# Routing of the second half moved into VectorE's expert program, and two more edits in the memory layer, in a decoder kernel

## The edit

The second half's routing leaves the attentions' block and the mixer's block and becomes the first thing of VectorE's program in the expert block, ahead of its tiles. TensorE gives the counts in the expert block before its step 0, that is behind the transposes of tiles 0 to 2 and the up projections of tiles 0 and 1, and reads expert numbers only once a new semaphore `placed` stands; so does ScalarE. The counts are read straight from PSUM but for one copy that is kept. Gates are computed ahead of the tile numbers. In the products two of three idle matmuls of a tile go, and VectorE's `low` waits for the key and query projection alone (`kq_projected`). In the recurrence the product buffer is doubled, so that GpSimd's multiply no longer waits for its own last sum; and in the steps with few sums (t = 1 to 8 and 54 to 62) `past` is weighed at the end of the step before, and the new lengths and the quadratic form come ahead of other work.

```diff
@@ -615,8 +615,6 @@
             both_ways(pe, step, 4, 6)
-            pe.wait_ge(summed, 2 * NT)
-            f.count_tokens(pe, back, 1)
@@ -684,7 +682,6 @@
             both_ways(act, step, 4, 6)
-            f.exponentials(act, 1)
@@ -774,7 +771,6 @@
             pull(64)
-            f.route(dve, back, 1)
@@ -839,7 +835,7 @@
             sem(n) for n in ("exp_asked", "exp_ready", "selected", "counted", "counts_read"))
-        self.routed, self.chain = sem("routed"), sem("chain")
+        self.routed, self.chain, self.placed = sem("routed"), sem("chain"), sem("placed")
         self.scattered, self.stored = scattered, stored
@@ -948,11 +944,10 @@
             pass
-        self.keep_counts(dve, counts, h)
-        for _ in self.place(dve, h):
+        for _ in self.place(dve, h, counts):
             pass
-    def place(self, dve, h):
+    def place(self, dve, h, counts=None):
@@ -961,12 +956,23 @@
-        dve.wait_ge(self.counts_read, h + 1)
-        src, stride, spare = "total", 1, ["even", "odd"]
+        if counts is None:
+            dve.wait_ge(self.counts_read, h + 1)
+            total, ranks = full("total"), full("equal")
+        else:
+            dve.wait_ge(self.counted, h + 1)
+            total, ranks = (counts[:, n * 256:(n + 1) * 256].rearrange("p (t e) -> p t e", e=E_N) for n in range(2))
+        now_at, src, stride, spare = total, "total", 1, ["even", "odd"]
         while stride < HALF:
             dst = spare[0]
-            dve.tensor_copy(big[dst][:, 0:stride, :], big[src][:, 0:stride, :])
-            yield from link(tt(big[dst][:, stride:, :], big[src][:, stride:, :], big[src][:, :HALF - stride, :], ALU.add))
+            dve.tensor_copy(big[dst][:, 0:stride, :], now_at[:, 0:stride, :])
+            if stride == 1 and counts is not None:
+                dve.tensor_copy(full("total"), total).then_inc(self.chain, 1)
+                self.links[0] += 1
+                dve.wait_ge(self.chain, self.links[0])
+            later, sooner = (full("total"), total) if stride == 1 and counts is not None else (now_at, now_at)
+            yield from link(tt(big[dst][:, stride:, :], later[:, stride:, :], sooner[:, :HALF - stride, :], ALU.add))
+            now_at = full(dst)
             src, stride, spare = dst, 2 * stride, spare[::-1]
@@ -982,23 +988,25 @@
         yield from link(tt(full("pos"), big[src][:, :, :], full("total"), ALU.subtract))
-        yield from link(tt(full("pos"), full("pos"), full("equal"), ALU.add))
+        yield from link(tt(full("pos"), full("pos"), ranks, ALU.add))
         yield from link(tt(full("pos"), full("pos"), rows(self.base[:, :]), ALU.add))
...
-        yield from link(tt(self.passed[:, :, :], self.tile_no[:, :].unsqueeze(2).to_broadcast([1, T // 2, E_N]),
-                self.ends[now][0:1, :].unsqueeze(1).to_broadcast([1, T // 2, E_N]), ALU.is_ge))
-        yield from link(red(self.expert_f[:, 0, :], self.passed[:, :, :], AX, ALU.add))
-        yield from link(ts(self.expert_f[:, 1, :], self.expert_f[:, 0, :], float(E_N - 1), None, ALU.min))
-        yield from link(dve.tensor_copy(self.expert_of[:, h * (T // 2):(h + 1) * (T // 2)], self.expert_f[:, 1, :]))
         if self.top2:
...
             tt(self.gate[:, 1, mine], small["e2"][:, :], self.gate[:, 0, mine], ALU.mult).then_inc(self.gated, 1)
+
+        yield from link(tt(self.passed[:, :, :], self.tile_no[:, :].unsqueeze(2).to_broadcast([1, T // 2, E_N]),
+                self.ends[now][0:1, :].unsqueeze(1).to_broadcast([1, T // 2, E_N]), ALU.is_ge))
+        yield from link(red(self.expert_f[:, 0, :], self.passed[:, :, :], AX, ALU.add))
+        yield from link(ts(self.expert_f[:, 1, :], self.expert_f[:, 0, :], float(E_N - 1), None, ALU.min))
+        dve.tensor_copy(self.expert_of[:, h * (T // 2):(h + 1) * (T // 2)], self.expert_f[:, 1, :]).then_inc(self.placed, 1)
+        yield
@@ -1054,6 +1062,7 @@
         xt_ps, up_ps, y_ps = ([ps(f"{n}{i}", [P, 512]) for i in range(2)] for n in ("xt", "up", "y"))
+        counts = ps("counts", [P, 512])
         loaded = [sem(f"x_loaded{i}") for i in range(2)]
@@ -1135,6 +1144,7 @@
             pool.tensor_scalar(spare[:, :], spare[:, :], float(K * B * S + 1), None, ALU.add).then_inc(numbered, 1)
+            pool.wait_ge(f.routed, 2)
             for n in range(K * HALF):
@@ -1153,6 +1163,9 @@
             def step(i):
+                if i.static and i.c == 0:
+                    f.count_tokens(pe, counts, 1)
+                    pe.wait_ge(f.placed, 2)
                 e_now = look(i)[0]
@@ -1199,6 +1212,10 @@
             def step(i):
+                if i.static and i.c == 0:
+                    if top2:
+                        f.exponentials(act, 1)
+                    act.wait_ge(f.placed, 2)
                 e_ahead = look(i)[1]
@@ -1223,6 +1240,8 @@
                         norm(2 * u + (part - 4) // 2, (0, 1) if part % 2 == 0 else (2, 3))
+            if not top2:
+                f.exponentials(act, 1)
             half_way(act, step, 3, 0, kind, MID)
@@ -1330,6 +1349,8 @@
                         shifts(2 * u - 1)
+            f.route(dve, counts, 1)
+            dve.wait_ge(f.placed, 2)
             dve.wait_ge(numbered, 2)
@@ -1397,7 +1418,7 @@
         batch_v = rows_out.rearrange("(g b t) r -> g b (t r)", b=8, t=S)
-        passed_pe = sem("passed_pe")
+        passed_pe, kq_projected = sem("passed_pe"), sem("kq_projected")
         kind = Eights
@@ -1481,17 +1502,15 @@
                         pe.wait_ge(v_copied, t.count(less=1))
-                    nc.tensor.matmul(p_ps[:, 0:2 * F], xt[:, s2, :], w_all[:, 0:2 * F], start=True, stop=True)
+                    nc.tensor.matmul(p_ps[:, 0:2 * F], xt[:, s2, :], w_all[:, 0:2 * F], start=True, stop=True).then_inc(kq_projected, 1)
                     nc.tensor.matmul(vt_ps[:, P:P + D], xt[:, s2, :], w_all[:, 2 * F:], start=True, stop=True)
                     nc.tensor.matmul(vt_ps[:, 0:P], w_all[:, 2 * F:], xt[:, s2, :], start=True, stop=True).then_inc(proj_ready, 1)
-                spin()
                 t = i
...
                     nc.tensor.transpose(q_ps[:, 0:P], q_bd[:, t.slot(2), :, :], k["ident"][:, :]).then_inc(q_turned, 1)
-                spin()
                 t = i
@@ -1606,7 +1625,7 @@
                 if t.exists():
-                    dve.wait_ge(proj_ready, t.count())
+                    dve.wait_ge(kq_projected, t.count())
                     if t.after(2):
@@ -1633,7 +1652,7 @@
         by_sum, by_value = (tables[:, at:at + S * (S + 1)].rearrange("p (t s) -> p t s", s=S + 1) for at in (0, S * (S + 1)))
-        prod = sb("prod", [P, S * S // 4 + S])
+        prod = sb("prod", [P, 2, S * S // 2])
         parts = sb("parts", [P, 2, S * S // 8 + S])
@@ -1673,17 +1692,16 @@
                 half, rest = t // 2 + 1, S - 2 - t
-                pr = prod[:, 0:rest * 2 * half].rearrange("p (a b) -> p a b", b=2 * half)
+                pr = prod[:, t % 2, 0:rest * 2 * half].rearrange("p (a b) -> p a b", b=2 * half)
+                some = rest
                 pool.wait_ge(weights_ready, t + 1)
-                if t:
-                    pool.wait_ge(sums_ready, t)
+                if t > 1:
+                    pool.wait_ge(common_ready, t - 1)
                 pool.tensor_tensor(pr, g[:, later(t), KK + 1:KK + 1 + 2 * half],
...
                 pool.wait_ge(multiplied, t + 1)
-                if t > 1:
-                    pool.wait_ge(common_ready, t - 1)
-                pool.tensor_tensor(parts[:, (t + 1) % 2, 0:rest * half].rearrange("p (a b) -> p a b", b=half), pr[:, :, 0:half], pr[:, :, half:2 * half],
-                                   ALU.add).then_inc(sums_ready, 1)
+                pool.tensor_tensor(parts[:, (t + 1) % 2, 0:some * half].rearrange("p (a b) -> p a b", b=half), pr[:, 0:some, 0:half],
+                                   pr[:, 0:some, half:2 * half], ALU.add).then_inc(sums_ready, 1)
                 for j in table_rows.get(t, ()):
@@ -1760,11 +1778,17 @@
             def add_up(t):
-                rows, half = slice(t + 1, S), (t + 1) // 2
+                half, some = (t + 1) // 2, S - 1 - t
                 dve.wait_ge(sums_ready, t)
-                dve.tensor_reduce(common[:, rows], parts[:, t % 2, 0:(S - 1 - t) * half].rearrange("p (a b) -> p a b", b=half), AX,
+                dve.tensor_reduce(common[:, t + 1:S], parts[:, t % 2, 0:some * half].rearrange("p (a b) -> p a b", b=half), AX,
                                   ALU.add).then_inc(common_ready, 1)
+            def weigh_past(t):
+                rows = slice(t + 1, S)
+                dve.wait_ge(common_ready, t)
+                return put(stt(out=past[:, rows], in0=common[:, rows], scalar=v["rho"], in1=g[:, rows, KK + t + 1], op0=ALU.mult, op1=ALU.mult))
+
+            past_ready = 0
             for t in range(S):
@@ -1779,30 +1803,47 @@
                 rest = slice(nx, S)
-                need(appended)
```

(49 more changed lines are left out.)

## The computation

```python
# layer 0: causal self attention, cross attention, then a mixture of 8 experts, top 2 of 8 by the gate
x = layernorm(x + self_attention(x)); x = layernorm(x + cross_attention(x, ctx))
topk_scores, topk_idx = top_k(x @ Wg.T, 2)                 # gates: softmax over the two
expert_out = (silu(x @ W1[e].T) * (x @ W2[e].T)) @ W3[e].T
x = layernorm(x + sum of gate * expert_out over the two)
# layer 1: a memory M that is updated token by token and normalised after each
def step(M, kv):
    surprise = norm(v_t - k_t @ M)
    M = M + eta * surprise * outer(k_t, v_t)
    return ln2(M)                                          # 64 steps, then out = (q @ M) @ Wout
x = layernorm(x + memory(x))
x = layernorm(x + mixer(x, ctx))                           # per-sequence gelu product with ctx
# and a mixture of 8 experts, top 1, with biases
probs = softmax(x @ Wr + br); idx = argmax(probs); gate = max(probs)
y = (relu(x @ W1[idx] + b1[idx]) @ W2[idx] + b2[idx]) * gate
x = layernorm(x + y)
```

## The kernel as it stood

| | us |
|---|---|
| median of three runs | 1787.13 (1786.3 to 1790.12) |
| the profiled execution | 1788.97, span in the profile 1787.2 |
| attentions' block: VectorE's last instruction (routing) ends | 670.0 |
| experts of layer 0: first tile load issued | 671.1 |
| products: first instruction | 984.9 |
| recurrence: first VectorE instruction, last | 1177.5, 1385.7 |
| mixer's block: VectorE's last instruction (routing) ends | 1577.3 |
| experts of layer 1: first tile load issued | 1579.4 |
| TensorE busy / VectorE / ScalarE / GpSimd | 1297 / 1301 / 1132 / 1123 |
| mean granted TensorE clock | 0.876 of full speed |

### Profiler output for the unedited kernel

The page is one execution under the profiler, slowest core; times in us unless marked ns, Lnnn a source line. Parts: engine busy times, 40 slices in busy tenths (PEclk is TensorE's granted clock), DMA queues, the critical chain, the costliest instruction groups (busy, mean ns, idle before and its releaser), DMA issues. The chain is left out here.

```text
span 1787.2 us, 59622 instructions
## 1 busy us (share of the span) xinstructions
PE 1297.3 (73%) x18131; PEld 1064.7 (60%) x18132; DVE 1300.8 (73%) x4685; ACT 1131.8 (63%) x3310; POOL 1123.2 (63%) x1595
## 2 busy tenths in 40 slices
PE   6999998999979938999750899900000897759990
PEld 4677776777757628999740567700000786659990
DVE  5899998899999864445635566658888688755675
ACT  4777776788858726777542455557667575536674
POOL 3877778633327867777773344357984565977663
PEclk9999999999989969999975899955555899979995
DMA  3344444422213313333535255410000454423344
GB/s 84 105 108 114 108 114 123 125 61 57 60 43 86 84 50 91 92 101 94 159 105 164 58 98 112 86 22 1 1 1 1 124 146 113 136 71 88 86 120 125
DMA packets 220579, 157.07 MB, mean 88 GB/s; under 512 B 28048, under 2 KB 204560, under 8 KB 220304
## 3 DMA queue, kind: packets, MB, share of 16 engines
q1 hardware_dynamic: 207112, 127.76, 28.0%
q0 software_dynamic: 13312, 27.49, 4.7%
HBM read 80.44 MB, written 65.14 MB: 81 GB/s over the span
## 5 line engine op out<-in xcount | busy, mean ns | idle before, releaser
L1142 POOL DMA_INDIRECT expert_outputs<-ffn_run_y_all,ffn_run_ids x224 | 218.8, 977 | 86.3 <-issue 46.9
L1172 PE MATMUL ffn_run_up_ps<-ffn_run_xt,ffn_run_w_now 128*128 128x128 f32 x1792 | 249.4, 284 | 25.5 <-ACT ffn_run_w_now L1209 13.3
L438 POOL TENSOR_TENSOR both_k_ex<-both_kt,k_pack 128x256 f32<-128x256 f32 x256 | 152.3, 615 | 179.7 <-ACT both_kt L652 179.7
L1172 PEld LDWEIGHTS ffn_run_up_ps<-ffn_run_xt,ffn_run_w_now 128*128 128x128 f32 x1792 | 225.2, 197 | 36.7 <-ACT ffn_run_xt L1208 25.9
L890 POOL DMA_INDIRECT tokens_by_expert<-ffn_x_all,ffn_dest x192 | 190.2, 991 | 53.4 <-issue 51.6
L1181 PE MATMUL ffn_run_y_ps<-ffn_weights,ffn_run_h 128*128 x1216 | 174.2, 277 | 0.7 <-DVE ffn_run_y_all L1317 0.5
L646 ACT COPY both_prob_t<-both_pt_ps_ps 128x512 f32<-128x512 f32 x256 | 137.7, 589 | 54.2 <-PE both_pt_ps_ps L581 51.6
L741 DVE TENSOR_REDUCE both_top<-both_s_ps_ps 128x16 f32<-128x1024 f32 x128 | 155.4, 1214 | 11.0 <-PE both_s_ps_ps L552 10.1
L1958 PE MATMUL mixer_m_ps<-mixer_mine,mem_state_coef 128*64 128x64 f32 x4 | 0.5, 334 | 223.5 <-DVE mixer_r L2096 223.5
L1181 PEld LDWEIGHTS ffn_run_y_ps<-ffn_weights,ffn_run_h 128*128 128x128 f32 x1216 | 155.5, 194 | 1.1 <-issue 1.1
L764 DVE TENSOR_TENSOR both_prob<-both_s_ps_ps,both_top 128x1024 f32<-128x1024 f32 x128 | 154.5, 1207 | 0.1
(11 more groups left out here) (311 smaller groups left out, 4025.0 us busy)
## 6 DMA issues: line engine op xcount, KB each, us to landing
ffn_run_x<-tokens_by_expert SPq DMA_DIRECT2D x56, 260.0 KB, 2.9
tokens_by_expert<-fill_zeros SPq DMA_DIRECT2D x32, 292.5 KB, 2.8
ffn_run_yg<-expert_outputs SPq DMA_DIRECT2D x16, 512.0 KB, 4.3
memory_rows<-products_row SPq DMA_DIRECT2D x15, 390.0 KB, 10.1
ffn_weights<-memory_rows SPq DMA_DIRECT2D x15, 390.0 KB
tokens_by_expert<-fill_zeros SPq DMA_DIRECT2D x32, 162.5 KB, 2.6
ffn_weights<-in_pack_ffn SPq DMA_DIRECT2D x16, 257.0 KB, 2.9
both_turned<-in_x_turned SPq DMA_DIRECT2D x64, 64.0 KB
```

The source lines that it names most:

```text
L438: pool.tensor_tensor(k_ex[:, t.slot(2), b, :, :], kt[:, t.slot(2), b * S:(b + 1) * S].unsqueeze(1).to_broadcast([P, 4, S]), k["head_mask4" ...
L1142: pool.indirect_dma_start(ys, bass.IndirectOffsetOnAxis(ap=ids[:, t:t + 1], axis=0), y_all[:, t, :], None)\
L1172: mm = nc.tensor.matmul(up_ps[t.slot(2)][:, c * P:(c + 1) * P], w_now[:, t.slot(2), c * P:(c + 1) * P], xt[:, t.slot(2), :], start=True, s ...
```

## Forecast, written ahead of the run

Different bounds: GpSimd's scatters and stores without slack in layer 0, TensorE's path in layer 1, a chain through VectorE in the products. 8.7 + 12 - 13 - 3 = about +4, so 1791 us, range 1776 to 1802.

## On the chip

Run time went up by 1.2%.

The changed kernel took 1811.42 us (median of four runs, 1804.27 to 1814.37) against 1788.11 us for the kernel before: ratio 1.0116, 95% interval 1.0095 to 1.0137, so slower, clear of the interval, by little over 1%. Measured once more, unaltered, on another occasion it took 1804.89 us against 1789.42 us: ratio 1.0083 (1.0065 to 1.0101). The profiled executions took 1809.73 and 1804.94 us, with spans of 1808.0 and 1803.2 us.

A forecast was written before the change was run, and what follows sets the result against it.

The forecast's parts named there:

- 20.7 us lost by the routing: Expert blocks: routing behind the block boundary delays layer 0's first scatter by 8.7 us and layer 1's first ReLU by 12.
- 16 won by products and recurrence: Products and recurrence stages: some 13 us saved over 64 tiles and 3 us saved in the recurrence.
- the gain of the products: Products: without two idle matmuls of 0.22 us each per tile, 64 tiles save some 13 us.
- 8.7 and 12 us: Layer 0's first scatter moves from 672.5 to about 681; layer 1's first ReLU from 1586.7 to about 1599.
- 3.3 us from GpSimd's last scatter to the opening: Attentions' end, layer 0: gap read at the mixer's end, so after the scatter ending at 659.1 the block opens about 662.4.
- 1.7 and about 3 us for the counts: Expert blocks: routing waits this long in layers 0 and 1, as TensorE counts only after two tiles' up projections.
- about 2.47 us: Products: tile interval once TensorE's order no longer binds, set by the chain through keys, VectorE, exponential and back.
- the 2.67 of the forecast: Products before the change: average time of a tile from one key transpose to the next, in us.
- if the clock stays at 2.4 GHz: Products: condition set on the saving of some 13 us over 64 tiles.
- Recurrence: forecast -3 us: Recurrence: in 17 of 63 steps work leaves the chain, about 0.15 us each, and GpSimd loses a wait elsewhere.
- The strongest other way: Products drop to 2.3 us a tile (-24 us), boundaries cost 3 us less: about 1777 us; chance of faster 0.30.

## Afterwards

### Why the prediction was wrong

The prediction was a small loss, +4 us (1791 us, range 1776 to 1802): 20.7 us lost by the routing, 16 won by products and recurrence. The direction was right. The step that failed is the gain of the products: 13 us were forecast, and with the routing put back they gave 5.6. The measured terms are +22.3 (routing part alone), -5.6 and -2.1 (recurrence), together +14.6; the loss was 15.5 us in one measurement and 23.3 in the first.

**Main cause.** The second half's routing stood at the end of VectorE's program in the attentions' and the mixer's block, where it ran beside GpSimd's last scatters of the first half. Behind the block boundary it begins only once GpSimd is done, and what follows it has to wait. The kernel with this part alone took 1811.07 us against 1788.79: +22.3 us; with it put back and all else changed, 1780.69 us. In layer 0 the expert block took 331 to 332 us from its opening in place of 313.9, since the first scatter comes 18.9 us after the opening in place of 1.4, and 64 scatters and 144 stores follow with no slack. Against these 18 us the block opens sooner, by 6.8 us in the first profile of the changed kernel and by 9.8 in the second, so layer 0 lost 11 us in one and 8.5 in the other (10.8 with the routing part alone). Layer 1 lost 14 us (221.8 us from opening to end with the routing part alone, 207.8 before): there GpSimd's own last scatter already held the boundary, so the block opened no sooner, and TensorE, which sets the end, stood idle while VectorE routed. I had forecast 8.7 and 12 us. That step was right in kind, and near in layer 0 and a little low in layer 1.

**Layer 1, the rest of the 14 us.** The first ReLU came 12.1 us later after the opening than before, as forecast. What I had put at nothing is what the idle time does to the clock. Between the counts (1594.7) and the first up projection behind the routing (1607.46) TensorE ran one transpose; the granted clock fell from 2.4 to 1.2 GHz at 1597.2 and rose again at 1610.9. So that tile's first eight matmuls took 2.05 us and its next eight 1.80 where the following tile's take 1.06, and the tile ended 13.7 us later after the opening than its counterpart before: 1.6 us more than it began later. Two things hold the engines there, and no run separates them: TensorE's first transpose behind the counts waits for the routing's last instruction (`ffn_expert_of`, the new `placed`), and the first ReLU for VectorE's `ffn_run_sums`, which stands behind the routing in VectorE's own program.

**The boundary.** I took 3.3 us from GpSimd's last scatter to the opening, as read at the mixer's end. There it held (3.45 us). At the attentions' end it was 6.68 us, in every profile of a kernel with the routing moved; in the kernel before, VectorE's routing hid it. What fills it was not found. It cost 3.4 us against the forecast, but the last scatter itself ended sooner than the 659.1 us before, at 657.6 in one profile of the changed kernel and 654.7 in the other. The block opened at 664.3 and 661.3 where 662.4 was forecast, and the first scatter came at 683.2 and 680.5 where the forecast had 681: the nearness of the second is in part luck.

**Counts.** I had said that VectorE would wait 1.7 and about 3 us for the counts behind two tiles' up projections. It waited 2.03 and 2.72. Asking TensorE for the counts first took 5.3 us off the routing part's 22.3, so the order on TensorE was a part of the loss and not its cause.

**Products: forecast -13 us; 5.6 us with the routing put back.** The interval, from one key transpose to the next, was forecast right for most tiles: about 2.47 us, where most took 2.42 to 2.59. What was missed is a limit outside TensorE. Each group of four tiles is stored to DRAM from a buffer of two groups, and the store takes some 10 us to land. The store and the waits for it in the changed kernel in this stage (issue: count, KB each, median us to landing; wait: engine and line, what it waited for, us in total, times, longest):

```profile
memory_rows<-products_row SPq DMA_DIRECT2D x15, 390.0 KB, 9.7
```

```profile
DVE products_row L1591 <- DMA memory_rows<-products_row: 8.7, 12, 1.3
```

Before, this wait was 0.2 us, once; with the routing put back 8.8 us, 12 times. Four tiles of 2.43 us (9.7) leave no slack for the store, so about every fourth interval is 2.7 to 3.5 us and the mean of the tiles at full clock is 2.53 where it was 2.65. This is read from the waits; no run changed the store or its buffer. With the routing put back the 63 intervals shrank from 167.1 to 159.9 us. At 2.47 us they would have taken 155.6, so 4.3 us are missing there, most of it behind the store and some 0.6 us at the half clock; another 1.1 us was never there, as the mean before was 2.65 us and not the 2.67 of the forecast; and of the 7 us won the tail gave 2 back: from the last key transpose to the recurrence 17.5 us in place of 15.5, as the last tables still had to be stored and read back.

**The clock at the start of the products.** I had written "if the clock stays at 2.4 GHz"; I had not asked when it gets there. With two of three idle matmuls gone, TensorE was granted 1.2 GHz up to 1023.8 us in one profile of the changed kernel, 27 us after the weight load of its first matmul of the stage, and for about 15 us in a second profile of the same program. With the routing put back it rose after 6.7 us but fell back for 3.4. In five profiles of kernels that keep the idle matmuls there it rose after 6.6 to 7.8 us and stayed. At 1.2 GHz a tile takes 3.7 us and not 2.43. The products took 191.8 us in the changed kernel's first profile and 187.1 in the second, 4.7 us apart. That is the largest difference between the two profiles but not the only one: the attentions' block was 3.0 us longer too and the other stages together some 3 us shorter, which leaves 4.8 us between the two spans (1808.0 and 1803.2). The Trainium skill, "TensorE: Matmul & The Clock Gate", Part 1, says that how many matmuls run before the rise is "run-variable"; the two profiles agree. The same section gives the point of the rise a spread of 500 ns; here the two profiles lie some 12 us apart, and the measurement decides. The kernel with the first idle matmuls kept took only 1.9 us less than the changed kernel beside it, within the spread of both. So a late clock is shown for two profiles, and a cost of it for one; that it explains the slowest runs of the first measurement (1813 and 1814 us) is inferred from their mean granted clocks, 0.865 and 0.866 where the 1804.27 us run had 0.871. In the second measurement runs of 1800.77 and 1806.89 us had 0.872 and 0.871, so the mean clock does not order them, and the 8 us between the two measurements stay open in part.

**Recurrence: forecast -3 us.** From the first to the last copy of a step's state it took 204.1 us before, 200.7 in the changed kernel and 202.0 with the routing put back; 203.2 with none of its edits but the routing moved. It gave 1 to 3 us, about as forecast.

**The strongest other way** named was a gain in products of 24 us and cheaper boundaries. Neither came: with the store in the way the tiles kept a mean of about 2.5 us, and the boundary at the attentions' end cost more, not less.

### What to carry to other kernels

Work at the end of one engine's program, beside another engine's last transfers, can be free; moved to the head of the next block it is paid in full, less what the block opens sooner, if everything there waits for it (here 18 us less 7 to 10 in layer 0, and all 14 in layer 1). Before moving work across a boundary read which engine held the boundary: where it was another engine (here GpSimd, whose last scatter is followed 3.3 us later by the opening before and 3.4 us after), the block opens no sooner. Count what an idle TensorE costs once it starts again: here 1.6 us on the first tile. Idle matmuls that look like filler in the steady state may be what brings the clock up at the start, so look at the granted clock there too, though here keeping them bought no time clear of the noise. And after shortening an interval, look for the next limit with a fixed time, here a 10 us store for four tiles.

### What the runs showed of the hardware

The time to the clock's rise from 1.2 to 2.4 GHz differed between two profiles of one unchanged program: about 27 and about 15 us after the weight load of the stage's first idle matmul, with TensorE 3.7 to 4.0 us busy in each window of 4 us from 1008 us to the later rise. With three idle matmuls of 512 columns a tile at the start it was 6.6 to 7.8 us in five profiles. In an idle stretch that began at 1594.7 us the granted clock fell to 1.2 GHz at 1597.2. The gap from GpSimd's last indirect DMA to the next block's first instruction was 6.67 to 6.68 us at one boundary in all five profiles that showed it, and 3.3 to 3.7 us at another.
